# First attention stage with the convolution folded into the projection's weights

### What does this kernel compute?

```python
residual = x
xz = jnp.einsum('btd,ed->bte', x, in_proj_w)
x_proj, z = (xz[..., :DI], xz[..., DI:])
y_fwd = _shift_right(_seq_mixer(x_proj, conv_fwd_w, conv_fwd_b, proj_fwd_w, proj_fwd_b))
x_flip = jnp.flip(x_proj, axis=1)
y_bwd = _shift_right(_seq_mixer(x_flip, conv_bwd_w, conv_bwd_b, proj_bwd_w, proj_bwd_b))
y_bwd = jnp.flip(y_bwd, axis=1)
y = y_fwd + y_bwd + x_proj * diag_weight
y = y * jax.nn.silu(z) * gate_scale
y = jnp.einsum('bte,de->btd', y, out_proj_w)
h = residual + y
# then layer norm of h with ln_g and ln_b
```

### What does the change do?

The convolution and the projection are both linear, and so is the input projection ahead of them, so one 128 x 256 weight for each tap and direction does all three. The new kernel makes these 14 weights at the start of the stage: ScalarE scales the rows of the projection by a tap, TensorE multiplies them with the input projection, and ScalarE stores the result. Each slab's mixer is then seven products for each direction and half of the channels, accumulated in PSUM, that read the normalized tokens `xf` at seven offsets. The convolution steps are gone from VectorE, ScalarE and GpSimd. The input products are still made, as `xp` and the gate need them. The token scaling moves from VectorE to ScalarE, the addition of `ln_b` to GpSimd, the stage is written out for 8 slabs instead of looping, and three slabs of each buffer are held. `xz_nat`, the input projection as loaded, is kept past setup.

```diff
+        xn = [sb(f"xn{i}", [P, NT, D]) for i in range(2)]
+        xf = [sb(f"xf{i}", [P, XW]) for i in range(3)]
+        xp = [sb(f"xp{i}", [P, HB, XW]) for i in range(3)]
+        gate = [sb(f"gate{i}", [P, HB, T]) for i in range(3)]
+        scaled = [sb(f"scaled{i}", [P, HB, DI]) for i in range(2)]
+        taps_w = sb("taps_w", [P, 2, TAPS, DI])
         mix = sb("mix", [P, 4, T])
...
         both = sb("both", [P, HB, T])
         both_d = sb("both_d", [P, HB, T])
         y = sb("y", [P, HB, T])
         nrm_g = sb("nrm_g", [P, NT, D])
...
         bank = [pb(f"bank{i}") for i in range(8)]
...
         block = ctx.enter_context(nc.Block())
         h = k["h"]
         FRONT = 5
         FRONT_BANK = (bank[6], bank[4], bank[5], bank[6], bank[4])
...
+        TURNS = (TAPS + 1) // 2
         def span(d, t):
             at = t if d == 0 else 2 * PAD - t
             return slice(at, at + T)
+        def slab(s):
+            return h[:, NT * s:NT * (s + 1), :]
         @block.sync
         def _(sp):
...
                 for dst, src in loads:
                     sp.dma_start(dst, src).then_inc(k["moe0_in"], 16)
         @block.vector
         def _(dve):
...
-            def conv(s, u, g, d=0):
-
-                dve.wait_ge(front_used, FRONT * s + 2 + g)
-                out = conved[u][:, d, g, :]
-                for t in range(TAPS):
-                    w = k["tap"][:, d, g, t:t + 1]
-                    if t == 0:
-                        ins = nc.vector.tensor_scalar(out, xp[u][:, g, span(d, t)], w, None, ALU.mult)
-                    else:
-                        st.need(st.n)
-                        ins = nc.vector.scalar_tensor_tensor(out, xp[u][:, g, span(d, t)], w, out, ALU.mult, ALU.add)
...
+            for i in range(3):
+                nc.vector.memset(xf[i][:, 0:PAD], 0.0).then_inc(edges, 1)
+                nc.vector.memset(xf[i][:, PAD + T:XW], 0.0).then_inc(edges, 1)
+                nc.vector.memset(xp[i][:, :, 0:PAD], 0.0).then_inc(edges, 1)
+                nc.vector.memset(xp[i][:, :, PAD + T:XW], 0.0).then_inc(edges, 1)
             nc.vector.memset(mix[:, 0:2, 0:1], 0.0).then_inc(edges, 1)
             nc.vector.memset(mix[:, 2:4, T - 1:T], 0.0).then_inc(edges, 1)
...
+            st = Marks(dve, dve_step)
+            def first_moments(s):
+                if s >= EARLY:
+                    dve.wait_ge(k["gathered"], 16 * NSEQ * NT)
+                if s:
+                    dve.wait_ge(nmr_ready, s)
                 for j in range(NT):
...
+                    n = st.mark(nc.vector.bn_stats(stats1[:, j, :], h[:, NT * s + j, :]))
                 st.need(n)
                 for j in range(NT):
...
+                    n = st.mark(nc.vector.bn_aggr(mv1[:, j, :], stats1[:, j, :]))
                 st.need(n)
...
+                nc.vector.tensor_scalar(negm[:], mv1[:, :, 0], -1.0, None, ALU.mult).then_inc(moments, 1)
+            def gated(s, g):
+                dve.wait_ge(silu_ready, 4 * s + HB + g + 1)
+                a = st.mark(nc.vector.tensor_tensor(both[:, g, :], mix[:, g, :], mix[:, 2 + g, :], ALU.add))
+                st.need(a)
+                b = st.mark(nc.vector.scalar_tensor_tensor(both_d[:, g, :], xp[s % 3][:, g, PAD:PAD + T],
+                                                           k["diag"][:, g:g + 1], both[:, g, :], ALU.mult, ALU.add))
+                dve.wait_ge(front_used, FRONT * s + 4 + g)
+                if s:
+                    dve.wait_ge(out_ready, s)
+                st.need(b)
+                nc.vector.tensor_tensor(y[:, g, :], both_d[:, g, :], gate[s % 3][:, g, :], ALU.mult).then_inc(y_ready, 1)
+            def last_moments(s):
+                dve.wait_ge(out_ready, s + 1)
+                for j in range(NT):
+                    n = st.mark(nc.vector.bn_stats(stats2[:, j, :], bank[7][:, D * j:D * (j + 1)]))
+                st.need(n)
+                for j in range(NT):
+                    n = st.mark(nc.vector.bn_aggr(mv2[:, j, :], stats2[:, j, :]))
+                st.need(n)
+                if s:
+                    dve.wait_ge(rstd2_ready, s)
+                nc.vector.tensor_copy(var2[:], mv2[:, :, 1]).then_inc(moments2, 1)
+            def residual(s):
+                for j in range(NT):
+                    n = st.mark(nc.vector.scalar_tensor_tensor(nrm_g[:, j, :], bank[7][:, D * j:D * (j + 1)],
+                                                               mv2[:, j, 0:1], k["ln_g"][:], ALU.subtract, ALU.mult))
+                st.need(n)
+                nc.vector.sem_inc(out_used, 1)
+                dve.wait_ge(rstd2_ready, s + 1)
+                dve.wait_ge(biased, s + 1)
+                for j in range(NT):
+                    st.mark(nc.vector.scalar_tensor_tensor(h[:, NT * s + j, :], nrm_g[:, j, :], rstd2[:, j:j + 1],
+                                                           h[:, NT * s + j, :], ALU.mult, ALU.add))
+                st.need(st.n)
+            for s in range(3):
+                first_moments(s)
+            dve.wait_ge(edges, 14)
+            for s in range(NSEQ):
+                if s:
+                    last_moments(s - 1)
+                    residual(s - 1)
+                for g in range(HB):
+                    gated(s, g)
+                if s + 3 < NSEQ:
+                    first_moments(s + 3)
+            last_moments(NSEQ - 1)
+            residual(NSEQ - 1)
         @block.gpsimd
         def _(pool):
...
+            def norm(s):
+                pool.wait_ge(moments, s + 1)
+                nc.gpsimd.tensor_tensor(var1[:], mv1[:, :, 1], k["eps"][:, 0:NT], ALU.add).then_inc(var_eps, 1)
+                pool.wait_ge(var_eps, s + 1)
+                if s:
+                    pool.wait_ge(xn_ready, s)
+                nc.gpsimd.tensor_tensor(rstd1[:], var1[:], k["mhalf"][:, 0:NT], ALU.pow).then_inc(rstd_ready, 1)
+                pool.wait_ge(rstd_ready, s + 1)
+                nc.gpsimd.tensor_tensor(nmr[:], negm[:], rstd1[:], ALU.mult).then_inc(nmr_ready, 1)
+            def norm2(s):
+                pool.wait_ge(moments2, s + 1)
+                nc.gpsimd.tensor_tensor(var2[:], var2[:], k["eps"][:, 0:NT], ALU.add).then_inc(var2_eps, 1)
+                pool.wait_ge(var2_eps, s + 1)
+                nc.gpsimd.tensor_tensor(rstd2[:], var2[:], k["mhalf"][:, 0:NT], ALU.pow).then_inc(rstd2_ready, 1)
+            def bias(s):
+                pool.wait_ge(xn_ready, s + 1)
+                nc.gpsimd.tensor_tensor(slab(s), slab(s), k["ln_b"][:].unsqueeze(1).broadcast_to([P, NT, D]),
+                                        ALU.add).then_inc(biased, 1)
+            for s in range(3):
+                norm(s)
             gather(pool, w, k, range(EARLY * NT, NSEQ * NT))
...
+            for s in range(NSEQ):
+                if s:
+                    norm2(s - 1)
+                bias(s)
+                if s + 3 < NSEQ:
+                    norm(s + 3)
+            norm2(NSEQ - 1)
         @block.tensor
         def _(pe):
...
+            pe.wait_ge(edges, 14)
+            def tokens(s):
                 pe.wait_ge(xn_ready, s + 1)
+                if s:
+                    pe.wait_ge(front_used, FRONT * (s - 1) + 4)
                 for j in range(NT):
...
+                    last = nc.tensor.transpose(bank[6][:, P * j:P * (j + 1)], xn[s % 2][:, j, :], k["ident"][:])
                 last.then_inc(front_ready, 1)
+            def products(s):
+                x = xf[s % 3][:, PAD:PAD + T]
                 pe.wait_ge(front_used, FRONT * s + 1)
                 for g in range(HB):
                     nc.tensor.matmul(FRONT_BANK[1 + g][:], k["xz_w"][:, P * g:P * (g + 1)], x,
...
                     nc.tensor.matmul(FRONT_BANK[3 + g][:], k["xz_w"][:, DI + P * g:DI + P * (g + 1)], x,
                                      start=True, stop=True).then_inc(front_ready, 1)
...
+            def tap_weights():
                 for d in range(2):
...
+                    for t in range(TAPS):
+                        pe.wait_ge(scaled_ready, TAPS * d + t + 1)
+                        if d and t % 2 == 0:
+                            pe.wait_ge(taps_used, t // 2 + 1)
                         for c in range(HB):
...
+                            last = nc.tensor.matmul(bank[t // 2][:, DI * (t % 2):DI * (t % 2 + 1)],
+                                                    k["xz_nat"][:, c, :], scaled[t % 2][:, c, :],
+                                                    start=(c == 0), stop=(c == HB - 1))
+                        last.then_inc(taps_ready, 1)
+            def mixer(s, d, g):
+                if s:
+                    pe.wait_ge(silu_ready, 4 * (s - 1) + 2 * d + g + 1)
+                pe.wait_ge(front_used, FRONT * s + 1)
+                for t in range(TAPS):
+                    last = nc.tensor.matmul(bank[2 * d + g][:], taps_w[:, d, t, P * g:P * (g + 1)],
+                                            xf[s % 3][:, span(d, t)], start=(t == 0), stop=(t == TAPS - 1))
```

(189 more changed lines are left out.)

42 lines of the change are left out of this document (2 added, 40 removed).

### What did one profiled run look like?

The page is one execution under the profiler, slowest core; times in us unless marked ns, Lnnn a source line. Parts: engine busy times, 40 slices in busy tenths (PEclk is TensorE's granted clock), DMA queues, the critical chain, the costliest instruction groups (busy, mean ns, idle before and its releaser), DMA issues. The chain is left out here.

```text
span 1203.4 us, 16723 instructions
## 1 busy us (share of the span) xinstructions
PE 757.0 (63%) x4231; PEld 609.8 (51%) x4231; DVE 879.7 (73%) x1918; ACT 485.4 (40%) x1170; POOL 656.4 (55%) x657
## 2 busy tenths in 40 slices
PE   2623455554448994366878787878788857079920
PEld 2211233332448993235665756565657646079920
DVE  0799999998753555769989888988898567336642
ACT  2234444432116663434444444545454211057720
POOL 6666655555255045744656464646474323773775
PEclk9767777777658997577979797978797975579965
DMA  5183000000013235000000000000000000144642
GB/s 96 35 257 72 0 0 0 0 0 1 0 34 97 74 92 118 15 1 1 1 1 1 1 0 0 0 1 0 0 0 1 1 0 12 52 132 140 164 117 74
DMA packets 85289, 47.91 MB, mean 40 GB/s; under 512 B 23028, under 2 KB 80632, under 8 KB 85240
## 3 DMA queue, kind: packets, MB, share of 16 engines
q1 hardware_dynamic: 60216, 24.55, 8.0%
q0 software_dynamic: 7168, 14.69, 4.4%
q10 hardware_dynamic: 17856, 8.13, 2.3%
HBM read 25.72 MB, written 21.63 MB: 39 GB/s over the span
## 5 line engine op out<-in xcount | busy, mean ns | idle before, releaser
L1602 DVE COPY s_we<-experts 128x642 f32 (+1 forms) x124 | 77.7, 628 | 61.4 <-DVE s_ys L1610 50.1
L1772 ACT ACTIVATE s_hid<-s_bank,s_we 128x128 f32<-128x128 f32 x340 | 101.2, 366 | 38.3 <-PE s_bank L1745 33.3
L504 DVE SCALAR_TENSOR_TENSOR a_conved<-a_xp,tap,a_conved 128x512 f32<-128x512 f32 x108 | 108.2, 1002 | 4.0
L579 POOL TENSOR_TENSOR a_conved<-a_conved,a_prod 128x512 f32<-128x512 f32 x70 | 107.4, 1535 | 6.1
L635 PE MATMUL a_bank<-out_w,a_y 128*128 128x128 f32 x128 | 31.7, 396 | 125.2 <-DVE a_y L543 125.2
L1745 PE MATMUL s_bank<-s_xt,s_we 128*128 128x128 f32 x680 | 102.0, 286 | 0.6 <-issue 0.4
L1734 PE MATMUL s_bank<-s_we,s_hid 128*128 128x128 f32 x680 | 98.9, 280 | 0.6 <-ACT s_hid L1772 0.6
L635 PEld LDWEIGHTS a_bank<-out_w,a_y 128*128 128x128 f32 x128 | 27.8, 301 | 131.8 <-DVE a_y L543 114.3
L1745 PEld LDWEIGHTS s_bank<-s_xt,s_we 128*128 128x128 f32 x680 | 88.8, 198 | 3.1 <-issue 2.4
L1734 PEld LDWEIGHTS s_bank<-s_we,s_hid 128*128 128x128 f32 x680 | 86.6, 194 | 2.2 <-ACT s_hid L1772 1.0
L1642 POOL DMA_INDIRECT rows_in<-s_xn_all,s_pos x64 | 63.2, 987 | 37.3 <-issue 19.2
(11 more groups left out here) (237 smaller groups left out, 2206.5 us busy)
## 6 DMA issues: line engine op xcount, KB each, us to landing
s_xs<-rows_in SPq DMA_DIRECT2D x124, 64.0 KB
rows_out<-s_ys ACTq DMA_DIRECT2D x124, 64.0 KB, 2.1
rows_in<-zeros SPq DMA_DIRECT2D x1, 4992.0 KB, 20.2
experts<-in_L_ffn_W SPq DMA_DIRECT2D x1, 2048.0 KB, 10.6
experts<-in_L_ffn_W SPq DMA_DIRECT2D x4, 512.0 KB, 6.2
out<-h SPq DMA_DIRECT2D x8, 256.0 KB, 2.3
experts<-in_L_ffn_b SPq DMA_DIRECT2D x8, 128.0 KB, 4.3
experts<-in_L_ffn_w SPq DMA_DIRECT2D x1, 1024.0 KB, 6.1
```

What stands on the lines that cost most here:

```text
L504: ins = nc.vector.scalar_tensor_tensor(out, xp[u][:, g, span(d, t)], w, out, ALU.mult, ALU.add)
L579: nc.gpsimd.tensor_tensor(out, first, prod[n % RING][:], ALU.add).then_inc(sum_ready, 1)
L1602: nc.vector.tensor_copy(we[u][:], k[f"experts{n}"][:, bass.ds(e, 1), :].rearrange("p a c -> p (a c)")).then_inc(w_copied, 1)
L1772: last = nc.scalar.activation(hid[v][:, g, :], bank[2 + v % 2][:, P * g:P * (g + 1)], func, bias=we[v][:, B1.start + g:B1.start + g + 1])
```

### What were the times without the change?

| What | Value |
|---|---|
| Median of three runs | 1210.3 us |
| Span of the profiled execution | 1203.4 us |
| VectorE busy | 879.7 us (73%) |
| TensorE busy (matmuls) | 757.0 us (63%) |
| GpSimd busy | 656.4 us (55%) |
| ScalarE busy | 485.4 us (40%) |
| Convolution steps on VectorE, L504 | 108 of them, 1002 ns each |
| Convolution sums on GpSimd, L579 | 70 of them, 1535 ns each |
| Convolution products on ScalarE, L673 | 98 of them, 715 ns each |

### What did the forecast say?

VectorE bound the old first stage; TensorE would set the new pace. Mixers starting near 76 us plus 248 us end the stage at 324 against 312.5, plus 2 us for half clock: 1224 us, range 1208 to 1244.

### Faster or slower?

The edit cost 0.71% of the run time.

The kernel takes 1218.71 us after the change (median of four runs, 1217.01 to 1219.14) against 1210.24 us before: a ratio of 1.0071 with a 95% interval of 1.0049 to 1.0094. It is slower by 0.7%, some 8.5 us. The profiled executions have spans of 1216.8 us and 1203.4 us: 13.4 us apart, 10.5 of them in the stage and 2.9 behind it.

A forecast was written before the change was run, and what follows sets the result against it.

The forecast's parts named there:

- TensorE sets the pace, at full clock: First attention stage after the change: 28 products a slab cost 24.0 us, a whole slab 30.5 us, at full clock.
- The whole from the first mixer to the end of the stage: First attention stage: 236 us for the slabs, unhidden SiLU and gating in the last two, final norm; 248 us in all.
- 2 us for half clock: First attention stage: 2 us added to its end for stretches where TensorE runs at half clock after waits.
- The gap that the SiLU and gating leave in the last two slabs: Last two slabs of the stage: nothing hides the SiLU and the gating, 3.5 us each.
- The making of the weights: Before the mixers, unhidden: from 52 us, fourteen taps with scalings and two rounds of stores take about 24 us.
- the strongest way to the other side: Tap weights at full clock, overlapped to 17 us from 50 us; mixers start at 67; 1212 us, within 0.5%: chance 0.20.
- The end of the stage: First attention stage: ends at 76 + 248 = 324 us against 312.5 before, with 2 us added for half clock.

### Why was the prediction right, and where its terms were off?

The main cause of the outcome: the change moved a stage bound by VectorE onto TensorE at nearly the same pace, and put 18 us of weight making ahead of it. A steady slab went from 33.8 us of VectorE (202.8 us for six) to 30.7 us of TensorE without a gap, and the last slab, which had been convolved ahead of its turn, got dearer by as much as the six had gained. With the making of the weights left out, the changed kernel took 1200.15 us instead of 1218.71, less than the 1208.76 us of the old kernel measured beside it; with one tap of seven left out of the mixers it took 1190.89 us.

- **TensorE sets the pace, at full clock.** The prediction took 28 products of two instructions, 0.43 us each, plus input, transpose and output work: 30.5 us a slab. Measured: 30.66 us in slabs 1 to 5, TensorE busy in all 153.3 us of them at a granted clock of 1.00. With six taps instead of seven a slab took 27.23 us, 3.43 us less for four products fewer, which confirms the price. Right.
- **The whole from the first mixer to the end of the stage.** Predicted 248 us and 2 us for half clock, measured 252.0. The gap that the SiLU and gating leave in the last two slabs was put at 3.5 us and is 3.27 us. The output products behind it ran at a granted clock of 0.57 over 4 us, the half clock that the 2 us had stood for. They took 4.2 and 4.5 us against 2.75 us in a steady slab, some 3 us in both slabs together. The mechanism was right, and the sum 2 us short.
- **The making of the weights.** Predicted 24 us from 52 us on, measured 18.0 us from 53.0 to 71.0. This is the term that was mis-sized, by 6 us; the strongest way to the other side, as the prediction told it, had 17 us for it, from 50 us on. The 24 us had TensorE's half clock mixed in, at 1.7 us a tap instead of 0.9. The clock was granted 1.00 in both rounds of products, each of which took about 7.5 us for seven taps. The two engines went in step, 2.13 us for two taps. ScalarE was scaling for 1.77 us of these (four scalings, 0.44 us each where 0.38 had been put) and waited for TensorE in the other 0.36 us. That the making is unhidden was right: without it 18.6 us of median went (17 us by the ratios to before).
- **The end of the stage.** Predicted 324 us and 2 us, measured 323.0 against 312.5 before. The weights took 6 us less, but they started 1 us later and the part behind them was 2 us longer, so half of the error cancelled, which is luck. The time was predicted as 1224 us and came out at 1218.7, 8.5 us above before where 14 had been forecast. 3 of these 5 us are the stage's; the rest lies between medians that stand 8.5 us apart and traces whose stages differ by 10.5, and no step accounts for it.
- **What the sum left unseen.** The prediction compared totals: the new stage added up against the old one's end. That gives nearly the right end, but not why so little is gained. The old stage had convolved its last slab ahead, under slab 6, so its last slab and norm took 17.0 us; with everything in the mixer's own products the last slab takes 36.3 us. That +19.3 us eats all of the 18.8 us that the six steady slabs gain, and is as large as the cost of the weights. Slab 0's convolution had likewise been done before the last embedding rows came at 62.1 us, when the old slab loop could start. The changed kernel was ready for its mixers at 53.0 us but for the weights. So of their 18 us only 8.8 us show as a later start.
- **Writing the loop out** had no term in the prediction. The old kernel with the stage written out took 1206.55 us, 0.9978 (0.9959 to 0.9998) of before: no cost, and a gain of about 2 us at the edge of what the interval can tell.
- **The parts that came with the fold.** Moving the token scaling from VectorE to ScalarE can gain nothing in the steady slabs of the new kernel, where TensorE has no gap and VectorE waits 181.7 us ahead of its gating. At the start it seems to cost some 2 us: TensorE waits 2.22 us for slab 1's scaled tokens and transposes them at 44.5 us, where it did so at 42.5 us before, after 0.69 us of waiting. That work is on the chain ahead of the weights; no run has the new kernel with the scaling on VectorE, so this is argued from the traces. In the old kernel, written out, the same move was worth 11.0 us (1195.58 us against 1206.55). So the old kernel, written out and with the scaling moved, is ahead of the fold by 1.8% (ratios to before of 0.9892 and 1.0071), some 22 us. No run tries the other parts that came with the fold, the addition of `ln_b` on GpSimd and the third set of buffers, by themselves.

TensorE's transposes of slab 1, before the change and then after it:

```profile
42.45 0.66 PE L603 MATMUL a_bank<-ident,a_xn 128*128 128x128 f32 x4 [0.69 <-ACT a_gate L662]
```

```profile
44.48 1.02 PE L615 MATMUL a_bank<-ident,a_xn 128*128 128x128 f32 x4 [2.22 <-ACT a_xn L692]
```

### What carries over to other kernels?

Before work is moved off the bounding engine, price the engine that receives it in its own instructions, per unit of work. Here TensorE got 24 us of products a slab in place of 7 us, to replace convolutions that VectorE and GpSimd had done side by side. With its other work it takes 30.7 us a slab against VectorE's 33.8, so a steady slab gained 3 us. Then count what a pipeline had hidden at its ends: work done ahead for the first and the last unit is free in the old kernel and full price in one that does it all at the unit's own turn, and with eight units that was as much as the steady gain. Weights made once per launch have to fit into a wait that is already there, or they must be earned back by the units: here 18 us against 3 us a slab, which is some six slabs' gain.

### What was not expected of the hardware?

The clock after a short wait was not the same in executions with the same work ahead. In the changed kernel TensorE idled 2.22 us ahead of slab 1's transposes and the first four instructions of the input products behind them took 3.78 us, at half clock. TensorE's timeline of the changed kernel:

```profile
44.48 1.02 PE L615 MATMUL a_bank<-ident,a_xn 128*128 128x128 f32 x4 [2.22 <-ACT a_xn L692]
46.19 3.78 PE L622 MATMUL a_bank<-a_xf,xz_w 128*128 128x512 f32 x4 [0.69 <-ACT a_xf L699]
```

With the making of the weights left out, and the same work ahead, it idled 2.46 us and the same four instructions took 1.99 us. The granted clock from 45.6 to 49.2 us was 1.00 there and 0.50 here. With six taps it idled 2.22 us again, and the four took 3.78 us. It makes the first mixer or the first scaling some 3 us earlier or later, a third of the effect under study. The Trainium skill, TensorE: Matmul & The Clock Gate, section "What's actually happening", describes a free-running activity window, which makes the moment of the switch vary from run to run; the traces agree with such a variation, and no run here shows the window itself.

The slowing that VectorE showed beside GpSimd's sums was passed on when its work changed. With the sums beside them, VectorE's four token scalings of a slab took 5.18 us in the old kernel and 3.97 us in the written-out one, where they took 1.1 us without sums. With the scalings gone from VectorE in the written-out kernel, 17.1 us of their 26.1 came back in other instructions, and the additions of the gating rose from 1213 to 1614 ns on average. After the fold, without GpSimd's sums, the same addition took 692 ns. The Trainium skill, SBUF — State Buffer, section "Who interferes with whom", says that a VectorE instruction with two SBUF inputs contends with a GpSimd instruction that reads SBUF. The addition has two such inputs, and its three times agree with that. The scaling reads one tensor and was slowed as well.
